# First slot of a two-layer-kind transformer: keys projected between the mixer's tiles, VectorE splits four weight chunks, later mask conversion and tail fetch

## What was changed

The keys of slot 0 (chunks 2 and 3) are projected, squared, rotated and scaled between the mixer's tiles, and the pass leaves these stages out for slot 0 (`later` in place of `at`). The first layer's low parts of chunks 0, 1, 4 and 5 are made by VectorE and no longer by GpSimd; those of 4 and 5, and the conversions of `small`, come behind the rotations of slot 0. The weight chunk 3 is fetched behind the rotary table and the scales. The second layer's tail (Wo, W1, W2) is fetched over the passes of slots 1 to 4, no longer at once at the start.

```diff
 # SyncE
-                first_weights(2, 3)
-                sp.dma_start(rope[:, 0, :, :], a["rope"][:, 0]).then_inc(D["consts"], 16)
+                first_weights(2)
+                sp.dma_start(rope[:, 0, :, :], a["rope"][:, 0]).then_inc(qks_in[0], 16)
                 scales(0)
-                first_weights(0, 1)
+                first_weights(3, 0, 1)
...
-                layer_tail(1)
...
-                    if t == 0 and i >= 2:
+                    if i == 0 and t:
+                        tail_piece(1, t - 1)
+                    if t == 0 and i >= 1:
 # TensorE
                     mix(0)
                     mix(1)
                     m_center(0)
+                    m_var(0)
                     mix(2)
-                    m_var(0)
                     m_center(1)
+                    m_var(1)
                     mix(3)
-                    m_var(1)
+                    project(0, 2)
                     m_center(2)
                     m_var(2)
+                    project(0, 3)
                     m_center(3)
                     m_var(3)
...
-                    at(project, p, 2)
+                    later(project, p, 2)
...
-                    at(project, p, 3)
+                    later(project, p, 3)
 # ScalarE
                 mixer_deviation(0)
+                split_x(0)
+                mixer_deviation(1)
+                square_chunk(0, 2)
                 split_weights(0, 3)
-                mixer_deviation(1)
-                split_x(0)
                 mixer_deviation(2)
                 split_weights(0, 0)
+                square_chunk(0, 3)
+                split_weights(0, 1)
+                inverse_norms(0, 1)
                 mixer_deviation(3)
-                split_weights(0, 1)
 # VectorE
+                def mask_and_gammas(s):
+                    if s:
+                        return
+                    split_weights(5)
+                    split_weights(4)
+                    dve.wait_ge(D["consts"], 16)
...
+                def split_weights(c):
+
+                    part = slice(c * CHUNK, (c + 1) * CHUNK)
+                    dve.wait_ge(w_high[c], 1)
+                    nc.vector.tensor_tensor(w_split[:, 1, part].bitcast(F32R), raw[:, part], w_split[:, 0, part], ALU.subtract).then_inc(w_low[c], 1)
...
-                mixer()
+                scan, mixture, normalise = mixer()
+                scan(0)
+                scan(1)
+                mixture(0)
+                scan(2)
+                mixture(1)
+                scan(3)
+                normalise(0)
+                split_x(0)
+                mixture(2)
+                normalise(1)
+                mixture(3)
+                rotate(0, 2)
+                sum_squares(0, 2)
+                normalise(2)
+                rotate(0, 3)
+                sum_squares(0, 3)
+                guard_norms(0, 1)
+                split_weights(0)
+                split_weights(1)
+                normalise(3)
...
                     at(rotate, p, 0)
                     at(rotate, p, 1)
                     at(gate_values, p - 3)
+                    at(mask_and_gammas, p)
                     at(tops, p - 1)
 # GpSimd
-                for c in (2, 3, 0, 1):
-                    split_weights(0, c)
+                split_weights(0, 2)
+                rotary_table(0)
+                split_weights(0, 3)
+                add_sine(0, 2)
+                add_sine(0, 3)
+                scale_heads(0, 2)
+                scale_heads(0, 3)
                 for p in range(SLOTS + BEHIND):
-                    at(keep_input, p - 1)
-                    at(rotary_table, p)
+                    later(rotary_table, p)
...
+                    at(keep_input, p - 2)
```

More of the change, by code:

```diff
@@ L191, in at, with later @@
                 stage(s, *args)
+        def later(stage, s, *args):
+            if 1 <= s < SLOTS:
+                stage(s, *args)
         def in_last(stage, s, *args):
@@ L717, in split_x @@
                     nc.scalar.activation(xs_high[:, s % 2, :], xa[:, tile_of(s % TILES)], ACT.Copy).then_inc(S["split_high"], 1)
-                def split_next_x(s):
-                    if s:
-                        split_x(s)
                 def square_chunk(s, c):
@@ L902, in _ @@
                     at(exponents, p - 2)
-                    at(split_next_x, p)
+                    later(split_x, p)
                     at(keep_turned, p - 1, 2)
@@ L911, in _ @@
                     at(deviation, p - 3)
-                    at(square_chunk, p, 2)
+                    later(square_chunk, p, 2)
                     split_next(p, 2)
                     split_next(p - 1, 5)
-                    at(square_chunk, p, 3)
+                    later(square_chunk, p, 3)
                     at(gelu, p - 3)
@@ L926, in _ @@
                     at(table_for_roots, p - 3)
-                    at(inverse_norms, p, 1)
+                    later(inverse_norms, p, 1)
                     split_next(p, 1)
@@ L946, in set_up @@
                     last.then_inc(S["set_up"], 1)
-                def small():
-                    dve.wait_ge(D["consts"], 32)
+                def mask_and_gammas(s):
[4 more added lines that the diff above has]
+                    dve.wait_ge(D["consts"], 16)
                     nc.vector.tensor_copy(ident_bf[:, :], ident[:, :]).then_inc(S["constants_done"], 1)
@@ L989, in normalise @@
                             nc.vector.tensor_tensor(xa[rows, dst], bank[("f0", "f1")[t % 2]][rows, 0:P], mixed[rows, tile_of(t)], ALU.mult).then_inc(S[done], 1)
[L991 to L1004, removed]
+                    return scan, mixture, normalise
+                def split_weights(c):
+                    part = slice(c * CHUNK, (c + 1) * CHUNK)
+                    dve.wait_ge(w_high[c], 1)
+                    nc.vector.tensor_tensor(w_split[:, 1, part].bitcast(F32R), raw[:, part], w_split[:, 0, part], ALU.subtract).then_inc(w_low[c], 1)
                 def split_x(s):
@@ L1257, in _ @@
                     at(scale_centered, p - 3)
-                    at(rotate, p, 2)
-                    at(sum_squares, p, 3)
+                    later(rotate, p, 2)
+                    later(sum_squares, p, 3)
                     at(add_bias, p - 3, 1)
-                    at(rotate, p, 3)
+                    later(rotate, p, 3)
                     in_last(scale_normal, p - 5)
                     at(scale_output, p - 2)
-                    at(sum_squares, p, 2)
+                    later(sum_squares, p, 2)
                     in_last(center_keys, p - 4)
@@ L1268, in _ @@
                     at(add_bias, p - 3, 0)
-                    at(guard_norms, p, 1)
+                    later(guard_norms, p, 1)
                     at(rotate, p, 0)
@@ L1307, in split_next @@
                 def split_next(s, c):
-                    if (0 if c < 4 else -1) <= s < SLOTS - 1 and s % TILES == TILES - 1:
+                    if 0 <= s < SLOTS - 1 and s % TILES == TILES - 1:
                         split_weights(s // TILES + 1, c)
@@ L1312, in rotary_table @@
                     i = s // TILES
-                    pool.wait_ge(qks_in[i % 2], 16 * (i // 2) + 16)
-                    if s == 0:
-                        pool.wait_ge(D["consts"], 32)
+                    pool.wait_ge(qks_in[i % 2], 16 * (i // 2) + 32 - 16 * (i % 2))
                     if s == 1:
@@ L1357, in _ @@
                 set_up()
-                for c in (2, 3, 0, 1):
-                    split_weights(0, c)
+                split_weights(0, 2)
[5 more added lines that the diff above has]
+                scale_heads(0, 3)
                 for p in range(SLOTS + BEHIND):
-                    at(keep_input, p - 1)
-                    at(rotary_table, p)
-                    at(add_sine, p - 1, 3)
-                    at(scale_heads, p - 1, 2)
+                    later(rotary_table, p)
+                    later(add_sine, p - 1, 3)
+                    later(scale_heads, p - 1, 2)
                     split_next(p - 1, 0)
-                    at(scale_heads, p - 1, 3)
+                    later(scale_heads, p - 1, 3)
                     at(add_sine, p - 1, 0)
@@ L1373, in _ @@
                     split_next(p - 1, 5)
-                    at(add_sine, p, 2)
+                    later(add_sine, p, 2)
                     split_next(p - 1, 4)
                     split_next(p, 2)
+                    at(keep_input, p - 2)
                 queries()
```

## The program it belongs to

```python
x = mixer(x)        # u = x @ W_in + b; linear scan over tokens; y = h @ C + x * D
x = layernorm(x)    # between all stages: x - mean, * rsqrt(var + eps)
for i in range(6):
    # local attention, 16 heads of 64, window 32
    q, k, v = split(shift_tokens(x) @ Wqkv[i], 3)           # 128 -> 3 * 1024
    q, k = l2norm(q) * q_scale[i], l2norm(k) * k_scale[i]
    q, k = rotary(q), rotary(k)
    s = q @ k.T * 8 + mask                                  # the window and the one before
    x = softmax(s) @ v @ Wo[i] + x
    x = gated_gelu_ffn(layernorm(shift_tokens(x))) + x
x = layernorm(x + global_attention(rmsnorm(x)))             # soft-clamped, 16 heads
x = layernorm(x + relu_squared_ffn(x))
```

## The kernel as it stood

| | before |
|---|---|
| time, median of 3 (lowest, highest) | 564.22 us (561.65, 564.38) |
| profiled execution: its time, span of the slowest core | 562.75 us, 560.9 us |
| busy share PE, DVE, ACT, POOL | 90%, 76%, 75%, 57% |
| 10 to 20 us: PE, DVE, ACT, POOL busy, granted clock, DMA share | 7.02, 5.34, 7.08, 5.44 us, 0.66, 0.95 |
| 20 to 30 us: the same | 4.79, 8.02, 2.39, 8.36 us, 0.59, 1.05 |
| 30 to 40 us: the same | 7.84, 8.25, 6.05, 8.79 us, 0.90, 0.87 |
| waits of 0 to 40 us: VectorE's `xs_low` for ScalarE's `xs_high` | 3.5 us in 2 waits, longest 2.0 us |
| landing of the first layer's weight chunks after issue | 6.5, 9.6, 10.0 us (least, median, most) |

### Its profile

How to read it: one execution, slowest core, us unless ns; L and a number is a source line. 1 busy time by engine, 2 the same in 40 slices (tenths; PEclk the granted TensorE clock), 3 DMA queues, 4 the chain that set the end, 5 groups by cost and what they waited for, 6 DMA issues and landing times.

```text
span 560.9 us, 18947 instructions; the slowest of 8 cores (555.3 to 560.9 us)
## 1 busy us (share of the span) xinstructions
PE 502.2 (90%) x7440; PEld 408.8 (73%) x7440; DVE 424.4 (76%) x732; ACT 421.9 (75%) x872; POOL 318.0 (57%) x298
## 2 busy tenths in 40 slices
PE   4579799999999999998999999999988997689986
PEld 3357788888887888887888888798877754434444
DVE  4768599988988999998999899989885442214345
ACT  3445597887987888887988889988875787486754
POOL 5795388556876569756687558956550000455520
PEclk9688899999999999999999999999998999889995
DMA  7975311444333444333345333354321000000000
GB/s 157 236 172 129 82 45 40 120 133 92 89 97 100 126 106 117 104 101 89 95 116 136 88 103 74 105 144 133 90 72 46 2 2 0 0 2 1 0 1 9
DMA packets 28422, 47.07 MB, mean 84 GB/s; under 512 B 5168, under 2 KB 7216, under 8 KB 28336
## 3 DMA queue, kind: packets, MB, share of 16 engines
q1 hardware_dynamic: 28192, 45.83, 32.0%
q10 hardware_dynamic: 144, 0.04, 0.0%
HBM read 20.29 MB, written 0.13 MB: 36 GB/s over the span
## 4 chain that ended last, share of the span: by engine, by line
PE 74%; DVE 9%; issue 8%; ACT 6%; DMA 1%; POOL 1%; SPq 0%; DVEq 0%; ACTq 0%
PE ps_f L429 8%; PE ps_s L411 7%; PE ps_f L450 6%; PE ps_s L389 5%; PE ps_gg L419 5%; PE ps_gg L359 4%; PE ps_gg L360 4%; PE ps_gg L361 4%; PE ps_o L367 3%; PE ps_gg L367 3%; PE ps_gg L399 3%; PE ps_f L463 3%; DVE products L1020 3%; PE ps_o L359 2%; PE ps_o L360 2%
## 5 line engine op out<-in xcount | busy, mean ns | idle before, releaser
L1333 POOL TENSOR_TENSOR qk<-qk,rnorm 128x512 f32<-128x512 f32 x96 | 98.4, 1044 | 109.8 <-ACT rnorm L735 109.8
L1327 POOL TENSOR_TENSOR qk<-products 128x512 f32<-128x512 f32 x96 | 121.9, 1280 | 7.5 <-DVE products L1020 7.5
L1020 DVE TENSOR_TENSOR products<-ps_gg,table 128x1024 f32<-128x1024 f32 x72 | 85.6, 1214 | 0.4 <-ACT square L726 0.4
L679 ACT ACT_TABLE_LOAD x53 | 68.0, 1283 | 2.1 <-PEq L1451 1.2
L1026 DVE TENSOR_REDUCE norm<-square 128x8 f32<-128x512 f32 x96 | 65.0, 678 | 0.7
L1305 POOL TENSOR_TENSOR w_split<-raw,w_split 128x512 fp32r<-128x512 f32 x36 | 46.4, 1293 | 14.3 <-ACT w_split L704 14.3
L726 ACT ACTIVATE square<-ps_gg 128x512 f32<-128x512 f32 x72 | 43.0, 597 | 9.7 <-PE ps_gg L361 9.3
L359 PE MATMUL ps_gg<-w_split,xs_high 128*128 128x512 f32 x96 | 43.6, 455 | 5.9 <-DVE products L1020 5.9
L429 PE MATMUL ps_f<-oT,tail 128*128 128x128 f32 x384 | 47.8, 279 | 0.0
L411 PE MATMUL ps_s<-v_block,pT 128*32 128x128 f32 x1536 | 47.1, 274 | 0.1
L411 PEld LDWEIGHTS ps_s<-v_block,pT 128*32 128x32 f32 x1536 | 40.4, 110 | 8.6 <-issue 8.1
(11 more groups left out here) (211 smaller groups left out, 1259.6 us busy)
## 6 DMA issues: line engine op xcount, KB each, us to landing
v_block<-v SPq DMA_DIRECT2D x144, 128.0 KB, 2.4
raw<-in_wqkv SPq DMA_DIRECT2D x42, 256.0 KB, 4.3
tail<-in_tail SPq DMA_DIRECT2D x24, 272.0 KB, 5.2
v_block<-v SPq DMA_DIRECT2D x84, 64.0 KB, 2.0
v_block<-v_block SPq DMA_DIRECT2D x2, 512.0 KB, 12.9
qks<-in_qks SPq DMA_DIRECT2D x6, 128.0 KB, 5.8
tail<-in_last SPq DMA_DIRECT2D x4, 176.0 KB, 2.8
rope<-in_rope SPq DMA_DIRECT2D x1, 384.0 KB, 9.7
```

The lines of the kernel that those rows point to most:

```text
L679: nc.scalar.preload_act_table_set(name)
L1020: nc.vector.tensor_tensor(products[:, c, :, :].rearrange("p k (h e) -> p k h e", e=E), heads(bank_of[c]).unsqueeze(1).to_broadcast([P, 2, ...
L1327: nc.gpsimd.tensor_tensor(split(qk[:, c, :]), split(products[:, c, 0, :]), split(products[:, c, 1, :])[:, :, ::-1, :], ALU.add).then_inc(a ...
L1333: nc.gpsimd.tensor_tensor(part, part, rnorm[:, s % 2, c, :].unsqueeze(2).to_broadcast([P, 8, E]), ALU.mult).then_inc(scaled[c], 1)
```

## Timing with the edit

Change in run time: +0.97%.

| | before | after |
|---|---|---|
| time, median of 6 | 562.69 us | 568.50 us (566.66 to 569.57) |
| ratio after to before | | 1.0097, 95% interval 1.0067 to 1.0127 |
| profiled execution: time, span of the slowest core | 562.75, 560.9 us | 566.66, 564.9 us |
| busy share PE, DVE, ACT, POOL | 90, 76, 75, 57% | 89, 75, 75, 56% |
| a tail piece (272 KB), median from issue to landing | 5.2 us | 4.4 us |

A forecast was written before the change was run, and what follows sets the result against it. The prediction held that the change acts only on the first 40 us, through when slot 1 begins. From 564.2 us it added 1.7 us of delay and took off 1.4 us of stall: 564.5 us, range 560.5 to 568.0.

The forecast's parts named there:

- the gain of the early keys is given back at the mixer's end: Mixer's end, slot 0: last deviation near 23.9 us instead of 17.2, query rotations near 27.6 us against 27.96 before.
- VectorE splits the two value chunks, an estimated 0.62 us each: Behind slot 0's query rotations: VectorE's subtractions, priced at half a rotation; value projections begin near 28.9 instead of 26 us.
- Slot 1 starts about 1.7 us later: End of slot 0's projections: value projections end near 31.4 instead of 29.7 us, adding 1.7 us to the time.
- a shorter stall, or one that absorbs part of the delay, as 1.4 us: TensorE's 2.87 us issue stall: with the second layer's tail no longer crowding the DMA, 1.4 us comes off.
- the sum: Whole kernel: 564.2 us plus 1.7 us later slot 1, less 1.4 us for the stall, giving 564.5 us.
- The strongest way to the other side: Mixer: ScalarE's queue blocks less than counted, most of TensorE's 4.96 us survives, about 560.5 us; faster by over 0.5%: 0.27.

## Looking back

### Why the prediction was wrong

The prediction was 564.5 us (560.5 to 568.0), about no change, as a delay of 1.7 us less 1.4 us of shorter stalls; 568.50 us was measured, ratio 1.0097 (1.0067 to 1.0127).

The main cause of the measured loss is that the low parts of the first layer's two value chunks were put on VectorE, behind the query rotations. TensorE, done with the queries, stands 4.28 us until 29.62 us, and its first value chunk begins at 30.0 instead of 25.8 us (medians of the cores). With these two subtractions given back to GpSimd alone the ratio fell from 1.0097 to 1.0033 (0.9997 to 1.0069); put on VectorE alone, in the kernel before with late conversions, they raised it from 0.9986 (0.9958 to 1.0014) to 1.0037 (1.0004 to 1.0070). These are 3.6 and 2.9 us, of a loss of 5.5 us.

Point by point:

- The step that the gain of the early keys is given back at the mixer's end held. The last tile's deviation was forecast to end near 23.9 us, and ended at 23.53; the query rotations near 27.6 us, and ended at 27.23. The second query chunk starts at 24.3 us, 24.4 before. In a kernel in which GpSimd made all low parts, putting ScalarE's last deviation ahead of the key norms brought the first query chunk 3.7 us forward and the first value chunk only 0.9 us, because GpSimd scaled the keys first.
- "VectorE splits the two value chunks, an estimated 0.62 us each" was mis-sized. The two subtractions took 2.37 us: the first 0.70 us, the second 1.75 us, as it started inside a sum of GpSimd's that ended at 28.97 us and itself ended 0.55 us behind it. Two others, which started at 21.19 and 21.79 us, ahead of GpSimd's next instruction (21.84 us), took 0.68 us each. The value projections began at 29.62 us on the slowest core, forecast near 28.9. The Trainium skill, "SBUF — State Buffer", section "Who interferes with whom", says that a VectorE instruction with two SBUF inputs contends with a GpSimd instruction that reads SBUF; the trace agrees, 1.75 against 0.68 us, and GpSimd's sum took 1.66 us beside them against 1.27 us for the one ahead of it.
- "Slot 1 starts about 1.7 us later" was too little, in part through this: the low part of x for slot 1 came 3.3 us later, the mask product ahead of the scores 2.6 us later.
- The failed step is "a shorter stall, or one that absorbs part of the delay, as 1.4 us". It had the wrong sign. The DMA share of 20 to 30 us did fall, from 1.05 to 0.19 on the slowest core, and the stall in the scores grew: its median over the cores is 3.0 us, and 1.6 us before, and from the mask product to the maxima 5.3 us passed and 3.7 us before. The 2.87 us that the forecast took from was the longest stall of the eight cores. So slot 0's maxima are 4.1 us late (2.6 and 1.5) where the sum had 0.3. With the second layer's tail fetched at once at the start again 4.6 us passed there, the median stall was 2.9 us, and the ratio was 1.0068 (1.0038 to 1.0098): where the tail was fetched made no clear difference to the stall. The place of the value chunks' low parts did, in one profiled execution each: given back to GpSimd, the median stall was 2.3 us instead of 3.0; put on VectorE in the kernel with late conversions, 3.1 instead of 1.4.
- The strongest way to the other side, that most of TensorE's 4.96 us wait would survive as a gain, did not happen: that wait is gone, and 3.55 and 4.28 us waits for the last deviation and for the value chunks stand in its place.

What stays open: why the stall in the scores grew (every one ends shortly behind a 16 KB transfer of an instruction queue, which began later behind the mask product, 2.3 instead of 0.5 us; what sets that start is not known), why the distance grows from 4.1 us at slot 0 to 5.7 us at slot 5 and is 4.5 us at slot 23, and how the remaining 1.9 us (1.0033) part between the interleaved keys, the conversions and noise. The keys between the mixer's tiles with all low parts by GpSimd and the tail early took 1.0024 (0.9999 to 1.0050) of before; the late conversions alone 0.9986.

### What to carry to other kernels

Work pulled ahead on in-order engines pushes back what it is put in front of: list, for each engine, what waits behind the moved stage, and follow the next consumer, not only the wait that goes away. A small operation that makes an operand for TensorE belongs where its input arrives, on whichever engine is free then, not behind the longest operations of the busiest one. And price it by a row of the same operation while the neighbour engine is at work: here one took 1.75 us that took 0.68 without it. A stall read from one core is no term either until the other cores have been looked at.

### What the runs showed of the hardware

VectorE's small operations depend on what GpSimd does beside them. The conversion of the identity (128x128, fp32 to bf16) took 1.30 us in the kernel before (17.88 us), while GpSimd was subtracting, and 0.21 us in the changed kernel at 29.44 us. The rows of the kernel before, behind that one:

```profile
17.80 1.29 POOL L1305 TENSOR_TENSOR w_split<-raw,w_split 128x512 fp32r<-128x512 f32 x1 [1.01 <-ACT w_split L704]
19.05 0.73 POOL L1320 TENSOR_TENSOR table<-rope,qks 128x256 f32<-128x256 f32 x1
19.10 0.77 DVE L951 CAST mask<-pT 128x128 bf16<-128x128 f32 x1
19.75 1.26 POOL L1305 TENSOR_TENSOR w_split<-raw,w_split 128x512 fp32r<-128x512 f32 x1
19.79 1.25 DVE L954 TENSOR_SCALAR gamma<-cols 128x8 f32<-128x8 f32 x1
```

Each of the three VectorE operations starts 0.04 to 0.08 us behind a GpSimd instruction and ends 0.03 to 0.09 us behind it, whatever its own size: 1.30, 0.77 and 1.25 us. With the value chunks given back to GpSimd, the operation on eight gammas took 1.25 us too, during GpSimd's sums (28.41 to 30.93 us), and all five conversions together took 0.7 us in the changed kernel (29.44 to 30.15 us), after GpSimd's sums had ended at 28.97 us. That they fell from 3.4 us (17.88 to 21.32 us, before) to 0.7 us with the operations unchanged was not expected. The overlap with GpSimd is what differs in the traces; it was not tried by itself.

In the scores of slot 0 TensorE stood still between its 123rd and 124th matmul, in every kernel and on every core, for nothing that the profile names. In all 64 core traces the stall ends 0.9 to 1.6 us behind the end of one 16 KB transfer of an instruction queue, and is in the main the longer, the later that transfer begins behind the mask product (correlation 0.89 over the 64; medians of the 8 cores of one profiled execution each):

| kernel | stall, us (least, most) | start of the transfer behind the mask product |
|---|---|---|
| late conversions alone | 1.4 (1.1, 3.9) | 0.4 us |
| before | 1.6 (1.0, 2.9) | 0.5 us |
| keys in the mixer, all low parts by GpSimd, last deviation ahead | 2.1 (1.9, 2.7) | 1.2 us |
| keys in the mixer, all low parts by GpSimd | 2.2 (1.6, 4.1) | 1.1 us |
| changed, value chunks' low parts by GpSimd | 2.3 (1.5, 3.0) | 1.2 us |
| changed, tail at the start | 2.9 (1.9, 3.5) | 1.8 us |
| changed | 3.0 (2.4, 3.8) | 2.3 us |
| late conversions, value chunks' low parts on VectorE | 3.1 (2.4, 3.6) | 2.0 us |

The transfer itself took 1.2 us before and 1.0 us after, and 1.0 us too with the tail at the start; that is 0.2 us of the 1.4 us that the prediction took off. That TensorE waits for its instructions there is argued from this order of events and not tested. Such a stall is no term to take off a sum unless a run has moved it.
